# Attention with gated experts on eight cores: maxima as bfloat16 pieces, a centred identity in the experts' products, and fewer fillers

### What does this kernel compute?

```python
def ref(x, ctx, g_xattn, g_ffn, Wq, bq, Wk, bk, Wv, bv, Wo, bo, Wr, A, Bw):
    # x, ctx: 128 batches x 64 tokens x 128; 16 heads of 8; 8 experts of rank 64
    q, k, v = heads(layernorm(x) @ Wq + bq), heads(ctx @ Wk + bk), heads(ctx @ Wv + bv)
    attn = softmax(q @ k.T / sqrt(8))      # the local mask |i - j| <= 64 holds for all of 64 tokens
    x = x + tanh(g_xattn) * (merge(attn @ v) @ Wo + bo)
    n = layernorm(x)
    gates = softmax of the top two of n[:, 0, :] @ Wr.T, zero elsewhere      # per batch
    out = sum over experts e of gates[b, e] * (n @ A[e].T) @ Bw[e].T
    return x + tanh(g_ffn) * (n + out)
```

### What was edited?

- Row maxima: the maxima are taken by tile over four banks at once (two operations of 1024 columns, not four of 512). Then three pieces are made: the upper half of each float32 word is its first bfloat16 piece; the word less that piece is the second word, and so again. PE reads the upper halves in place as bfloat16, transposes them with a bfloat16 identity, and `spread`, which now has three rows per head, adds the pieces up.
- Exponentials: one operation of 2048 columns in all parts but the last.
- Keys: from part 2 on DVE masks heads 0 and 1, ScalarE heads 2 and 3.
- Experts: GpSimd builds the centred identity for all 128 outputs and adds it to the experts' products, so `centred_out` goes and `experts_out` starts its own sums.
- Fillers: two less before the first transposition, half a one less after it, four new ones in the tail.
- DVE's order at the start: the second part's statistics come after the first queries, and the experts' mask after the first maxima.

```diff
+        def upper_half(words):
+            return words[:].rearrange("p t g r -> p (t g) r").bitcast(BF16).rearrange("p n (r h) -> p n r h", h=2)[:, :, :, 1]
...
+            def centres():
+
+                pool.wait_ge(masks_ready, 6)
+                pool.tensor_tensor(tg_centre[:].rearrange("p c (k h) -> p c k h", h=16),
+                                   eye_hc[:].rearrange("p c (k o) -> p c k o", o=1).to_broadcast([P, HC, HC, 16]),
+                                   h16_mask[:].rearrange("p (a b h) -> p a b h", a=1, b=1).to_broadcast([P, HC, HC, 16]), ALU.mult).then_inc(tg_centre_ready, 1)
+                pool.wait_ge(tg_centre_ready, 1)
+                pool.wait_ge(tg_ready, 1)
+                pool.tensor_scalar(tg_centre[:], tg_centre[:], -1.0 / D, tg[:, 1:2], ALU.add, ALU.mult).then_inc(tg_centre_ready, 1)
+
+            def add_centres(half):
+                pool.wait_ge(tg_centre_ready, 2)
+                pool.wait_ge(mix_taken, half + 1)
+                part = slice(4 * half, 4 * half + 4)
+                pool.tensor_tensor(mix[:, part, :], mix[:, part, :], tg_centre[:, part, :], ALU.add).then_inc(mix_ready, 1)
...
             clear_vb(0)
+            pool.wait_ge(eye_ready, 2)
+            centres()
             rstd1_of(2)
             normalise1(2)
...
-            pool.tensor_scalar(tg_centre[:], centre[:], tg[:, 1:2], ones_col[:, 0:1], ALU.mult, ALU.mult).then_inc(tg_centre_ready, 1)
+            add_centres(0)
...
+            def mask_keys(p, heads):
+                act.wait_ge(k_taken, p + 1)
+                if p >= 2:
+                    act.wait_ge(s_filled, p - 1)
+                for j in heads:
+                    nc.scalar.activation(km[p % 2][:, :, j, :], kT[p % 2][:].rearrange("p (b k) -> p b k", b=PART_B), ACT.Copy,
+                                         scale=head_mask[:, j:j + 1]).then_inc(k_masked, 1)
...
                 act.wait_ge(st_filled, p + 1)
+                if p < LAST:
+                    nc.scalar.activation(wT[p % 2][:].rearrange("p g a q -> p (g a q)"), ps_s[:], ACT.Exp, scale=DH ** -0.5).then_inc(weights_ready, GROUP_PAIRS)
+                    return
...
                 take_topT(p)
+                if p < LAST:
+                    mask_keys(p + 1, (2, 3))
...
-                for g in range(GROUPS):
-                    nc.vector.tensor_reduce(s_top[p % 2][:, :, g, 0:GROUP_HEADS], s_bank(g).rearrange("p (t j k) -> p t j k", t=PART_TILES, k=SEQ),
-                                            AX_X, ALU.max).then_inc(s_max, 1)
+                scores = ps_s[:].rearrange("p (g t j k) -> p g t j k", g=GROUPS, t=PART_TILES, k=SEQ)
+                for t in range(PART_TILES):
+                    nc.vector.tensor_reduce(s_top[p % 2][:, t, :, 0:GROUP_HEADS], scores[:, :, t, :, :], AX_X, ALU.max).then_inc(s_max, 1)
+                for c in range(PIECES - 1):
+                    dve.wait_ge(s_max if c == 0 else s_split, PART_TILES * (p + 1) if c == 0 else 2 * p + 1)
+                    here = slice(GROUP_HEADS * c, GROUP_HEADS * c + GROUP_HEADS)
+                    left = slice(GROUP_HEADS * c + GROUP_HEADS, GROUP_HEADS * c + 2 * GROUP_HEADS)
+                    nc.vector.tensor_tensor(s_top[p % 2][:, :, :, left].rearrange("p t g j -> p (t g) j"),
+                                            s_top[p % 2][:, :, :, here].rearrange("p t g j -> p (t g) j"),
+                                            upper_half(s_top[p % 2])[:, :, here], ALU.subtract).then_inc(s_split, 1)
...
             statistics1(0)
             take_bias()
+            normalise1(0)
+            mask_keys(0, range(GROUP_HEADS))
+            take_queries(0)
             statistics1(1)
-            normalise1(0)
-            mask_keys(0)
-            take_queries(0)
+            row_max(0)
             expert_mask()
-            row_max(0)
...
                 for t in range(PART_TILES):
-                    last = nc.tensor.transpose(ps_z[:, P * t:P * t + P], s_top[p % 2][:, t, :, :].rearrange("p g r -> p (g r)"), ident[:])
+                    pieces = upper_half(s_top[p % 2])[:, GROUPS * t:GROUPS * t + GROUPS, :].rearrange("p n r -> p (n r)")
+                    last = mm(ps_z[:, P * t:P * t + P], pieces, ident_b[:], start=True, stop=True)
...
             k_projection(0)
-            keep_warm(4, s_bank(3))
+            keep_warm(2, s_bank(3))
             inputs_T(0)
-            keep_warm(2, s_bank(3))
+            keep_warm(1, s_bank(3))
+            keep_warm(1, s_bank(3), 256)
...
-            centred_out(0)
             x1_T(LAST)
-            centred_out(1)
             logits(1)
             experts_out(0)
             experts_out(1)
+            keep_warm(1, s_bank(2))
             first_deviations(1)
-            centred_out(2)
-            centred_out(3)
+            keep_warm(2, s_bank(2))
             spread_gates(1)
+            keep_warm(1, s_bank(2))
```

More of the change, by code:

```diff
@@ L28 @@
 GROUPS, GROUP_ROWS = 4, 32
+PIECES = 3
 GROUP_HEADS = HEADS // GROUPS
@@ L82, in block_attention_experts @@
         row_of_32 = sb("row_of_32", [P, GROUP_ROWS])
-        spread = sb("spread", [P, GROUP_HEADS, SEQ])
+        ident_b = sb("ident_b", [P, P], BF16)
+        piece_rows = sb("piece_rows", [P, GROUP_HEADS])
+        spread = sb("spread", [P, GROUP_HEADS, SEQ], BF16)
         ones_pair = sb("ones_pair", [P, GROUP_PAIRS, GROUP_ROWS])
@@ L105, in block_attention_experts @@
         c_all = sb("c_all", [P, D])
-        tg_centre = sb("tg_centre", [P, P])
+        eye_hc = sb("eye_hc", [P, HC, HC])
+        tg_centre = sb("tg_centre", [P, HC, D])
         mix = sb("mix", [P, HC, D])
@@ L132, in block_attention_experts @@
         s_top = each(sb, "s_top", 2, [P, PART_TILES, GROUPS, GROUP_ROWS])
-        topT = each(sb, "topT", 2, [P, PART_TOK])
+        topT = each(sb, "topT", 2, [P, PART_TOK], BF16)
         wT = each(sb, "wT", 2, [P, GROUPS, GROUP_PAIRS, PART_TOK])
@@ L188, in block_attention_experts @@
         pair_cleared, pair_ready, top_cleared = sem("pair_cleared"), sem("pair_ready"), sem("top_cleared")
-        vb_cleared, centre_ready = sem("vb_cleared"), sem("centre_ready")
+        vb_cleared, centre_ready, eye_ready = sem("vb_cleared"), sem("centre_ready"), sem("eye_ready")
         bw_cleared, bw_placed = sem("bw_cleared"), sem("bw_placed")
@@ L193, in block_attention_experts @@
         a_steps, a_ready = sem("a_steps"), sem("a_ready")
-        mix_filled, mix_ready = sem("mix_filled"), sem("mix_ready")
+        mix_filled, mix_taken, mix_ready = sem("mix_filled"), sem("mix_taken"), sem("mix_ready")
         ln1_steps, rstd1_ready, xn_ready = sem("ln1_steps"), sem("rstd1_ready"), sem("xn_ready")
@@ L200, in block_attention_experts @@
         v_filled, v_taken = sem("v_filled"), sem("v_taken")
-        s_filled, s_max = sem("s_filled"), sem("s_max")
+        s_filled, s_max, s_split = sem("s_filled"), sem("s_max"), sem("s_split")
         topT_filled, topT_taken = sem("topT_filled"), sem("topT_taken")
@@ L312, in _ @@
             pool.iota(col_u[:], [[1, EXPERTS]], base=0, channel_multiplier=0).then_inc(consts, 1)
+            pool.memset(eye_hc[:], 0.0).then_inc(eye_ready, 1)
+            pool.wait_ge(eye_ready, 1)
+            pool.affine_select(out=eye_hc[:], in_=eye_hc[:], compare_op=ALU.not_equal, fill=1.0,
+                               base=0, pattern=[[-1, HC], [1, HC]], channel_multiplier=0).then_inc(eye_ready, 1)
             pool.memset(bw_diag[:], 0.0).then_inc(bw_cleared, 1)
@@ L326, in _ @@
             add_bias(1)
-            pool.wait_ge(tg_ready, 1)
-            pool.wait_ge(centre_ready, 1)
-            pool.tensor_scalar(tg_centre[:], centre[:], tg[:, 1:2], ones_col[:, 0:1], ALU.mult, ALU.mult).then_inc(tg_centre_ready, 1)
+            add_centres(0)
             rstd2_of(0)
@@ L336, in _ @@
                 pick_first_tokens(p)
+                if p == LAST - 1:
+                    add_centres(1)
             for p in MOE[0]:
@@ L423, in take_expert_products @@
                 act.wait_ge(mix_filled, half + 1)
-                nc.scalar.activation(mix[:, 4 * half:4 * half + 4, :].rearrange("p c d -> p (c d)"), ps_y[:], ACT.Copy, scale=tg[:, 1:2]).then_inc(mix_ready, 1)
+                nc.scalar.activation(mix[:, 4 * half:4 * half + 4, :].rearrange("p c d -> p (c d)"), ps_y[:], ACT.Copy, scale=tg[:, 1:2]).then_inc(mix_taken, 1)
             def tangent(n):
@@ L489, in masks @@
                 dve.wait_ge(masks_ready, 2)
-                nc.vector.tensor_scalar(spread[:], row_of_32[:, 0:GROUP_HEADS].rearrange("p (j o) -> p j o", o=1).to_broadcast([P, GROUP_HEADS, SEQ]),
+                nc.vector.tensor_reduce(piece_rows[:], row_of_32[:, 0:PIECES * GROUP_HEADS].rearrange("p (c j) -> p j c", c=PIECES), AX_X, ALU.add).then_inc(masks_ready, 1)
+                dve.wait_ge(masks_ready, 3)
+                nc.vector.tensor_scalar(spread[:], piece_rows[:].rearrange("p (j o) -> p j o", o=1).to_broadcast([P, GROUP_HEADS, SEQ]),
```

(42 more changed lines are left out.)

### What does the profiler show before the change?

The page is one execution under the profiler, slowest core; times in us unless marked ns, Lnnn a source line. Parts: engine busy times, 40 slices in busy tenths (PEclk is TensorE's granted clock), DMA queues, the critical chain, the costliest instruction groups (busy, mean ns, idle before and its releaser), DMA issues.

```text
span 60.8 us, 2766 instructions; the slowest of 8 cores (58.8 to 60.8 us)
## 1 busy us (share of the span) xinstructions
PE 54.3 (89%) x1183; PEld 38.8 (64%) x1183; DVE 42.3 (70%) x127; ACT 32.5 (53%) x78; POOL 21.5 (35%) x47
## 2 busy tenths in 40 slices
PE   2989999999998999987999999999979999979800
PEld 0317443685777677765678766877848897869500
DVE  1519923398968599996799994999582997634430
ACT  2704321689499966299824499626981153250300
POOL 4884796000004999951930005000005003271000
PEclk9999999999999999999999999999999999999999
DMA  0873896000000000000000000000000000002222
GB/s 0 121 238 98 249 274 218 15 0 0 11 0 0 11 0 11 5 0 0 16 0 11 0 0 11 0 0 11 0 0 11 0 0 0 0 11 84 89 94 79
DMA packets 2317, 2.53 MB, mean 42 GB/s; under 512 B 257, under 2 KB 2050, under 8 KB 2306
## 3 DMA queue, kind: packets, MB, share of 16 engines
q1 hardware_dynamic: 2162, 2.23, 11.7%
q10 hardware_dynamic: 144, 0.13, 1.9%
HBM read 1.84 MB, written 0.52 MB: 39 GB/s over the span
## 4 chain that ended last, share of the span: by engine, by line
PE 57%; DVE 19%; ACT 9%; DMA 6%; issue 4%; DVEq 0%
DVE s_top L550 8%; PE ps_s L762 8%; DMA w_qk<-w_qk_dram 6%; PE ps_s L691 4%; PE ps_s L781 4%; PE ps_y L726 4%; PE ps_s L887 3%; ACT wT L414 3%; PE ps_o L818 3%; PE ps_s L792 3%; PE ps_s L922 3%; DVE rden L567 3%; DVE km L534 3%; PE ps_z L714 2%; ACT qm L389 2%
## 5 line engine op out<-in xcount | busy, mean ns | idle before, releaser
L550 DVE TENSOR_REDUCE s_top<-ps_s 128x8 f32<-128x512 f32 x16 | 9.9, 684 | 3.3 <-PE ps_s L762 3.3
L291 POOL TENSOR_TENSOR rstd<-var_eps,minus_half 128x2 f32<-128x2 f32 x4 | 2.8, 700 | 20.2 <-DVE var_eps L509 20.2
L414 ACT ACTIVATE wT<-ps_s 128x1024 f32<-128x1024 f32 x8 | 7.7, 1016 | 4.0 <-PE ps_s L792 4.0
L389 ACT ACTIVATE qm<-qT,head_mask 128x256 f32<-128x256 f32 x16 | 6.8, 496 | 0.0
L276 POOL TENSOR_TENSOR rstd<-var_eps,minus_half 128x2 f32<-128x2 f32 x4 | 2.9, 717 | 10.1 <-DVE var_eps L509 10.1
L818 PEld LDWEIGHTS ps_o<-wT,vb 128*32 128x32 f32 x256 | 4.8, 110 | 1.4
L567 DVE RECIPROCAL rden<-ps_o 128x256 f32<-128x256 f32 x3 | 5.2, 1744 | 0.0
L534 DVE TENSOR_SCALAR km<-kT,head_mask 128x256 f32<-128x256 f32 x16 | 5.1, 380 | 0.1
L281 POOL TENSOR_SCALAR xn<-xt,mean_var,rstd 128x128 f32<-128x128 f32 x6 | 4.9, 827 | 0.4 <-POOL rstd L276 0.2
L818 PE MATMUL ps_o<-wT,vb 128*32 128x64 f32 x256 | 5.0, 219 | 0.0
L762 PE MATMUL ps_s<-km,qT 32*64 32x256 f32 x128 | 4.5, 386 | 0.4 <-ACT wT L414 0.2
(11 more groups left out here) (141 smaller groups left out, 109.2 us busy)
## 6 DMA issues: line engine op xcount, KB each, us to landing
xt<-x_dram SPq DMA_DIRECT2D x4, 128.0 KB, 4.8
cT<-ctxT_dram SPq DMA_DIRECT2D x4, 128.0 KB, 5.5
out_dram<-res SPq DMA_DIRECT2D x4, 128.0 KB, 2.1
a_in<-a_dram SPq DMA_DIRECT2D x1, 256.0 KB, 4.7
bwT<-bwT_dram SPq DMA_DIRECT2D x1, 256.0 KB, 6.5
w_rest<-w_rest_dram SPq DMA_DIRECT2D x1, 132.5 KB, 5.7
w_qk<-w_qk_dram ACTq DMA_DIRECT2D x1, 129.0 KB, 3.7
rows<-rows_dram SPq DMA_DIRECT2D x1, 0.5 KB
```

Of the source, the lines that this page charges most:

```text
L389: nc.scalar.activation(qm[:, :, j2, a, :], qT[p % 2][:].rearrange("p (b q) -> p b q", b=PART_B), ACT.Copy, scale=head_mask[:, j:j + 1]).th ...
L414: nc.scalar.activation(wT[p % 2][:, :, a, :], ps_s[:].rearrange("p (g a q) -> p g a q", a=GROUP_PAIRS, q=PART_TOK)[:, :, a, :], ACT.Exp, s ...
L550: nc.vector.tensor_reduce(s_top[p % 2][:, :, g, 0:GROUP_HEADS], s_bank(g).rearrange("p (t j k) -> p t j k", t=PART_TILES, k=SEQ), AX_X, AL ...
```

### How long did it take before?

| | |
|---|---|
| median of 3 runs | 61.76 us (61.62 to 62.13) |
| the profiled execution | 62.65 us, span of its slowest core 60.8 us |
| PE busy | 54.3 us (89%) |
| DVE busy | 42.3 us (70%) |
| ACT (ScalarE) busy | 32.5 us (53%) |
| POOL (GpSimd) busy | 21.5 us (35%) |
| granted PE clock, 8 cores | 0.988 to 1.0 of full speed |
| chain that ended last | PE 57%, DVE 19%, ACT 9%, DMA 6% |

### What was predicted before the run?

Bound: a four-part loop with PE, DVE and ScalarE each nearly full, 8.3 to 8.8 us per turn. Gains 0.45 + 0.7 + 0.2 + 0.2 less 0.3 make 1.25 us, or 60.5 us; stated 60.6, range 59.8 to 61.9.

### Did it help?

The kernel now needs 1.4% more time.

The changed kernel took 63.0 us (median of 4 runs, 62.64 to 63.11) against 61.95 us for the kernel before in the same comparison (61.62 to 62.13): a ratio of 1.0145, 95% interval 1.009 to 1.0201. It is slower by about 1 us, where 1.25 us less was forecast, and outside the stated range. The profiled execution took 63.11 us; its slowest core, core 6, spans 60.9 us.

What follows compares the result with a forecast made beforehand.

Steps and rivals of the forecast that it cites:

- GpSimd's own lateness: GpSimd running late with its new work may cost 0.3 us, subtracted from the summed gains.
- the rival: GpSimd's two 1024-element operations delay its third normalisation nearly 3 us, PE waits about 2; end 62.4 us; slower-by-over-1% chance 0.13.
- The four key maskings: DVE in parts 2 and 3: two of four maskings of 380 ns given back, 0.76 us.
- Subtraction of the maxima: On PE in each turn: one bfloat16 pass for two float32 instructions per product, 0.89 us to about 0.45.
- The two small DVE subtractions: Between the maxima and their transpose: two dependent DVE operations add together about 0.4 us.
- Turn from the third to the fourth scores: The loop's turn after the one between second and third scores: 0.2 us less.
- Turn from the second to the third: Between second and third scores, where DVE's chain ends last: 0.7 us less.
- The last part: Last of the four parts: nothing more gained, because its longer DVE list takes it back.
- The start: Removing two of four fillers brings first scores about 0.9 us forward; half lost at the first exponential, 0.45 us kept.
- The tail: Centred products go, but the path runs through DVE's top-two and gate steps: 0.2 us at most.

### Why was the prediction wrong?

**The main cause.** GpSimd's operations for the centred identity hold up DVE. A DVE operation on SBUF data, other than a reduction, that started while GpSimd multiplied 1024 elements (1.93 us) ended only when that product had ended: `wo_g`, the gated output weights, took 1.66 us in place of 0.29 on the slowest core, and `a_mean`, the experts' means, 0.85 to 0.96 us in place of 0.17 on the six cores where `wo_g` came ahead of the product. Behind them hang the centring of the experts, the first exponential and the second scores, so the distance from the first to the second scores became 10.86 and 10.87 us on the two cores with the long `wo_g` and 9.65 us on the six others, where the kernel before has 8.63 to 9.47. With GpSimd's part of the centring left out (the output then lacks the centred tokens) and all else of the change kept, the kernel took 61.11 us against 63.05 us for the change on the same chip: 1.94 us, more than the whole loss. With the two operations alone added to the kernel before, their results unused, the time rose by the ratio 1.0114 (interval 1.0027 to 1.0202).

The Trainium skill, page "SBUF — State Buffer", section "Who interferes with whom", says that VectorE and GpSimd share a pair of SBUF ports under an exclusive lock, that `tensor_scalar` in a two-port mode and, beside a GpSimd instruction that reads SBUF, operations with two SBUF inputs contend for it, and that a `tensor_reduce` does not. The traces agree in which operations were caught: `wo_g`, `a_mean` and the key maskings (one SBUF input, written to SBUF) and, where the two operations ran 8 us later, the subtraction of the pieces (two SBUF inputs, 1.71 us for a pair of 0.42), while the reduction `a_sum` kept its 0.67 us, the row maxima, which read PSUM, their 2.36 us, and the copy `wr_c`, also from PSUM, its 0.15 us. In which mode an operation ran, or what it waited for inside, the traces do not show.

**The step that failed.** The forecast priced GpSimd's new work only by GpSimd's own lateness: its two operations of 1024 elements delay its third normalisation, which cost 0.3 us in the sum, and in the rival nearly 3 us of delay and an end at 62.4 us. What they do to DVE, which runs beside them, it put at nothing. The lateness did not come. The two took 1.93 and 1.12 us (the rival had 3.0 and 4.7), and the normalisation behind them still waited 2.41 us for DVE. The cost lay with the engine that ran beside them. The rival's 62.4 us came near the measured time for a reason that was not there.

**The sign that was missed** stood in the trace before. The four key maskings of one part took 1.66 us while GpSimd added a bias, and 1.13 us in the next part, with GpSimd idle (timelines of the kernel before, start us, us, what):

```profile
25.15 1.66 DVE L534 TENSOR_SCALAR km<-kT,head_mask 128x256 f32<-128x256 f32 x4
...
33.77 1.13 DVE L534 TENSOR_SCALAR km<-kT,head_mask 128x256 f32<-128x256 f32 x4
```

```profile
25.27 0.82 POOL L287 TENSOR_TENSOR xc<-xt,c_all 128x256 f32<-128x256 f32 x1
```

The forecast had read these maskings as a group, with a mean of 380 ns for each, and that mean mixed both.

**The other terms.** Without GpSimd's centring the kernel took 0.98 of the time of the kernel before (0.9675 to 0.9923), about 1.2 us less, where the gains of the forecast add up to 1.55. The parts came out differently:
- Subtraction of the maxima: forecast from 0.89 to 0.45 us, measured 0.22 us on the chain. The two small DVE subtractions were sized rightly, 0.4 us.
- Turn from the third to the fourth scores: 0.2 us forecast, 0.5 measured (8.39 to 7.89); 0.23 us of the difference is the mis-sized subtraction of the maxima.
- Turn from the second to the third: 0.7 us forecast. Without GpSimd's centring it is 0.7 to 0.8 (8.70 to 8.76 us before, 7.90 to 8.05); with it, 0.3 us on core 4, and on the slowest core, core 6, it grew to 9.08. The key maskings gave back more than the 0.76 us that the forecast had: 1.66 us for four before, 0.61 us for two.
- The last part: nothing forecast, nothing measured (8.95 and 9.00 us).
- The start: forecast were first scores 0.9 us earlier and 0.45 us of it kept. The first scores of the median core moved from 8.97 to 8.61 us, and nothing is seen of it at the second scores: 17.9 us before and 17.85 us without GpSimd's centring, in the median of the cores of one execution each. Where the load of bwT, the experts' second matrices, lands late, the second scores follow it by 8.15 us before and by 8.1 us without GpSimd's centring.
- The tail: 0.2 us forecast, about 0 measured (15.44 and 15.45 us to the end). A new filler ahead of the deviations' product costs what the dropped products save; with that filler moved behind, the product came 0.32 us earlier and the end nearly 0.3.

**The lowered clock** is a companion, not the cause. In a second run of the change six cores had a long `wo_g`. Five of them had a hole of 1.5 to 1.9 us in PE's work, and behind it the granted clock of three of the five fell to 0.50, that is 1.2 GHz. Their third scores came 19.93 to 19.95 us after the first, against 19.77 to 19.79 us on the three cores that kept the clock: 0.15 us. That is a net price. The slow stretch delayed the key maskings of the third part by 0.9 us, and there they missed most of GpSimd's next long operation and took 0.88 to 1.01 us in place of 1.63. With fillers in the hole the kernel still took 63.38 us.

**The later additions of GpSimd** (1.27 us each), which were left out together with the two operations, hold up DVE too. The first begins at about 25.5 us. On the cores with a long `wo_g` and the full clock the two key maskings beside it took 1.63 us, where they take 0.61 us without GpSimd's centring, and the third scores came 8.9 us after the second, not 7.9 to 8.05. So the 1.94 us do not belong to the two operations alone; how they divide stays open, as the additions were not left out by themselves.

### What carries over to other kernels?

Work given to GpSimd isn't free because GpSimd is idle: ask which DVE operations will start while it runs, and whether the path waits for one of them. Here one long GpSimd operation cost a tiny DVE operation its whole remaining length: `a_mean`, 4 elements, took 0.95 us. Moving the 1.93 us product by 8 us changed the victim from `wo_g` to a subtraction of 32 elements. In a profile such a stall looks like busy time of DVE (43.6 us with the change, 41.9 us without GpSimd's centring), so compare the durations of one operation between its occurrences, not its mean.

### What did the runs show of the hardware?

- A DVE operation of 4 elements per partition took 0.95 us beside a GpSimd product, and 0.17 us alone; one of 128 elements 1.95 us and 0.29 us. A reduction of 512 elements took 0.67 us in both cases.
- GpSimd's times do not scale from small forms: 1024 elements took 1.93 us (product of two broadcast inputs) and 1.12 us (immediate and one pointer), where 0.37 and 0.59 us for 128 elements suggested up to 4.7 us.
- The sixteen bfloat16 products of 32 by 64 with 256 columns that subtract the maxima took 0.22 us on the chain, a quarter of the 0.89 us that they took in float32, as 32 instructions.
- Similar gaps in PE's work lowered the clock on some cores and not on others: in one run three cores with gaps of 1.50 to 1.92 us fell to 0.968 to 0.972 in the mean, two with 1.59 and 1.79 us stayed at 1.0.
